# SyncE waits for the features before it issues the first transfer that clears the back matrix

## The diff under test

In the first block SyncE waits until both parts of the load of x have landed (16 counts each) before it issues the first 4 clears. The 21 others, in the next block, come after them on the same engine.

```diff
                     sp.wait_ge(s_recd, 1)
                     sp.dma_start(rec_dst.rearrange("(p j) f -> p j f", p=128), rec_d[:]).then_inc(s_rd, 16)
                     sp.wait_ge(s_blank, 1)
+                    sp.wait_ge(s_x, 32)
                     clear_back(sp, 0, FIRST_ZEROS)
                     sp.wait_ge(s_rd, 16)
```

## The program it belongs to

```python
h = jnp.maximum(_layernorm(x, axis=-1), 0.0)
x = x + _L0_gnn_ref(h, W1, a1, W2, a2, src, dst)        # two graph attention layers
h = jnp.maximum(_layernorm(x, axis=-1), 0.0)
x = x + _L1_gnn_ref(h, src, dst, iw, ow, gamma, beta,   # one gated step, sums over edges both ways
                    W_in, b_in, W_out, b_out, W_x2i, b_x2i, W_h2h)

# inside the first layer
z = jnp.einsum('ni,hoi->nho', h, W1)
e = _leaky(es[src] + ed[dst])
alpha = _segment_softmax(e, dst, n)
m = jax.ops.segment_sum(alpha[:, :, None] * z[src], dst, num_segments=n)

# inside the last one
a_in = jax.ops.segment_sum(feat_in[src] * iw[:, None], dst, num_segments=N)
a_out = jax.ops.segment_sum(feat_out[dst] * ow[:, None], src, num_segments=N)
```

## The kernel as it stood

| | |
|---|---|
| time, median of 3 | 2528.56 us (2527.43 to 2531.32) |
| profiled execution, its time | 2526.37 us |
| its span | 2524.1 us |
| mean granted TensorE clock | 0.763 |
| busy: PE, DVE, POOL, ACT | 73%, 63%, 66%, 19% |
| DMA, mean over the span | 139 GB/s |

### Its profile

One profiled execution on the slowest core, in us unless ns is written; L12 is line 12 of the kernel. 1 busy time (PEld: TensorE's weight loads), 2 busy tenths in 40 slices (PEclk: granted clock), 3 DMA queues, 4 the chain that ended last, 5 costly groups with the idle time before them and its releaser, 6 DMA issues. The chain is left out here.

```text
span 2524.1 us, 44094 instructions
## 1 busy us (share of the span) xinstructions
PE 1831.1 (73%) x8957; PEld 1212.4 (48%) x8958; DVE 1597.8 (63%) x5135; ACT 467.3 (19%) x1860; POOL 1677.5 (66%) x1759
## 2 busy tenths in 40 slices
PE   0485771776676666461788988885389999999985
PEld 0245761444444444450333333333278778778752
DVE  3498995777777777682655555556455555555556
ACT  0310001555555555000000000001100000000024
POOL 2327776777777776776777777777676666666632
PEclk9995555778777878555666555565799999999999
DMA  9946860333333332790333333332355565555523
GB/s 343 426 136 147 161 126 13 105 106 106 105 105 105 107 105 58 205 238 1 100 104 106 104 105 105 104 105 73 108 184 176 185 198 182 173 195 195 167 87 116
DMA packets 141711, 351.51 MB, mean 139 GB/s; under 512 B 40221, under 2 KB 60885, under 8 KB 135112
## 3 DMA queue, kind: packets, MB, share of 16 engines
q0 software_dynamic: 73536, 166.29, 23.0%
q1 hardware_dynamic: 58336, 175.80, 22.0%
q10 hardware_dynamic: 9738, 8.49, 1.3%
HBM read 283.63 MB, written 66.82 MB: 139 GB/s over the span
## 5 line engine op out<-in xcount | busy, mean ns | idle before, releaser
L1058 POOL DMA_INDIRECT ag_rowb<-z_tab,ag_ixb x832 | 790.1, 950 | 269.1 <-issue 222.1
L1162 DVE TENSOR_TENSOR acc<-acc,bank 125x261 f32 (+2 forms) x1248 | 526.6, 422 | 478.3 <-PE bank L1210 434.5
L1210 PE MATMUL bank<-ag_rowb,ag_selb 128*125 128x257 f32 (+1 forms) x1664 | 694.2, 516 | 120.6 <-DVE ag_selb L1142 50.8
L1210 PEld LDWEIGHTS bank<-ag_rowb,ag_selb 128*125 128x125 f32 x1664 | 346.3, 238 | 450.3 <-DVE ag_selb L1142 269.1
L1058 POOL DMA_INDIRECT ag_rowb<-h_tab,ag_ixb x416 | 400.1, 962 | 194.8 <-issue 110.2
L1485 POOL DMA_INDIRECT back<-stage_bw,stage_bp x392 | 402.6, 1027 | 133.4 <-issue 122.5
L1918 PE MATMUL bank<-hb,block_in 125*125 125x257 f32 (+1 forms) x1450 | 375.1, 381 | 35.6 <-DMA block_in<-back 35.6
L1214 PE MATMUL bank<-ag_scl,ag_selb 128*125 128x261 f32 x832 | 295.6, 511 | 50.4 <-ACT ag_scl L1078 17.1
L1918 PEld LDWEIGHTS bank<-hb,block_in 125*125 125x125 f32 (+1 forms) x1450 | 272.6, 188 | 80.3 <-DMA block_in<-back 36.4
L1214 PEld LDWEIGHTS bank<-ag_scl,ag_selb 128*125 128x125 f32 x832 | 196.2, 252 | 131.5 <-DVE ag_selb L1145 66.2
L909 PE MATMUL bank<-s_part,es_sel_o 125*128 125x100 bf16 (+1 forms) x2496 | 155.8, 234 | 117.1 <-DVE es_e L891 48.5
(11 more groups left out here) (302 smaller groups left out, 1617.4 us busy)
## 6 DMA issues: line engine op xcount, KB each, us to landing
back<-zero SPq DMA_DIRECT2D x25, 1812.5 KB, 44.4
block_in<-back SPq DMA_DIRECT2D x25, 1812.5 KB, 8.5
es_rows_l<-row_local SPq DMA_DIRECT2D x104, 256.0 KB
es_rows_o<-row_other SPq DMA_DIRECT2D x104, 256.0 KB
ag_rowb<-z_tab,ag_ixb POOLq DMA_INDIRECT x832, 2.8
ag_rowb<-h_tab,ag_ixb POOLq DMA_INDIRECT x416, 2.8
back<-stage_bw,stage_bp POOLq DMA_INDIRECT x392
gate_tab<-base_res SPq DMA_DIRECT2D x25, 250.0 KB
```

The source lines that it names most:

```text
L1058: nc.gpsimd.indirect_dma_start(rows[:, k % RB, 0:D], None, table, bass.IndirectOffsetOnAxis(ap=ix[:, k:k + 1], axis=0)).then_inc(s_rows[k ...
L1162: nc.vector.tensor_tensor(o, o, bank[k % BANKS][0:TN, 0:W], ALU.add).then_inc(s_added, 1)
L1210: nc.tensor.matmul(o[:, 0:W], sel[:, k % RING, :], rows[:, k, 0:W], start=True, stop=True).then_inc(s_product, 1)
```

## Timing with the edit

Change in run time: -0.95%.

| | before | after |
|---|---|---|
| time, median of 4 runs of each | 2527.99 us | 2504.76 us (2503.15 to 2506.55) |
| ratio, with its 95% interval | | 0.9905 (0.9884 to 0.9926) |
| span of the profiled execution | 2524.1 us | 2502.6 us |
| mean granted TensorE clock | 0.763 | 0.740 |

The kernel became 23.2 us faster by the medians; the ratio puts the gain at 0.95%. The forecast was 2488 us, with a range up to 2504.

The account below looks back on a forecast made before the run. Early on the kernel was taken as bound by the wait for x; the scatter, needing cells (149 us) and clears (152 us), would start 40 us earlier: 2528.6 - 40 = 2488.6, taken as 2488 us, range 2472 to 2504.

Parts of the forecast that it names:

- forecast saving of 40 us: First block: GpSimd's scatter would start near 152 us instead of 192.02, 40 us earlier, and all later blocks likewise.
- The wait for x bounds the start of this block: Start of first block: x nearly alone lands at about 28 us; statistics start at about 38 instead of 84.85, 45 earlier.
- GpSimd's keys cost the path a few microseconds: Between statistics and comparisons: GpSimd has some 20 us of keys to make, costing the path a few of them.
- the compared cells are ready at about 149 us: Ahead of GpSimd's scatter: the compared cells would be ready at about 149 us instead of 192.02.
- The clears that GpSimd's scatter also waits for end near 152 us: First stretch: engines full until about 145 us; giving up 2 to 3 MB between 14 and 28 us moves the clears' end.
- The scatter sets the end of the block, and what it gains arrives: End of this block: the scatter sets it; all later blocks stay as they are, 40 us earlier.
- The prediction's rival: Aggregations: two more 63 us slices granted 0.5 instead of 0.8, each giving back some 22 us; about 2532 us; no separate chance.

## Looking back

### Why the forecast saving of 40 us came to 23

**The main cause.** VectorE gets x 42.2 us earlier, but the comparison of keys behind the projection takes 14.4 us longer, because TensorE's clock falls to half ahead of it. The clock falls in a pause of 2.37 us in which TensorE waits for GpSimd's cells, a pause that the kernel before did not have. With the pause filled by unread products the comparisons took 51 us at a granted clock of 1.00; with a pause of 3.25 us put into the kernel before, they took 65.5 us at 0.50 and the kernel 16.6 us more (2542.77 beside 2526.13 us). Behind this bound stands a second one. With the pause filled alone the kernel took 2502.59 us beside 2504.76, which the runs do not tell apart, since GpSimd's scatter then waited for the last clear until 163.97 us. Only with the pause filled and 12 of the 25 clears moved behind the scatter did it start at 153.24 us.

**The wait for x bounds the start of this block: right.** The transfers of the clears had held up x until 84.85 us. With x nearly alone on the transfer engines the wait ended at about 31.6 us, where 28 was forecast, and the statistics began at 42.63, where 38 was forecast. Both misses are the landing of x, some 4 us later than its rate from 15 us on had promised; the store of the edges' records (0.8 MB) moved in the same time. The block could end only after SyncE's four clears, so that GpSimd and ScalarE began the next one 3.6 us later than before (38.78 beside 35.16 us for ScalarE). The forecast's own 38 us stood 46.9 us before 84.85, where it went on with 45.

**GpSimd's keys cost the path a few microseconds: the size was right, the consequence was missed.** Before, GpSimd made the keys while everybody waited for x. Now VectorE's statistics run beside them, and GpSimd asks for the edges' rows 22.8 us behind the first statistics (65.40 - 42.63) instead of 16.7 (101.52 - 84.85). The comparisons start 4.1 us later, counted from the statistics. VectorE is late with them: it waited 8.90 us for the edges' rows, 1.56 before, and was free only 0.97 us ahead of its first comparison, 2.89 before. GpSimd's lateness also moves the end of its work on the cells behind the end of the projection: 96.1 us against 94.3, where it had been 132.3 against 135.8. That is the pause that costs the clock. The step that failed is "the compared cells are ready at about 149 us" (the cells that GpSimd's scatter needs, behind the comparisons): it moved the comparisons as they were, at a clock of 1.00 and with the engines in the old order. They were ready at 168 us, after 69.2 us of comparisons and what follows them instead of 54.8.

**The clears that GpSimd's scatter also waits for end near 152 us: missed, by 12 us.** With the pause filled, GpSimd had its cells at 153 us but waited for the last clear until 163.97. The forecast took the clears to end at about 145 us before and to lose 2 to 3 MB of work. In the trace the clears' queue is all but empty by 140 us before (3.41 MB from 130 to 140, 0.09 MB from 140 to 145), so they took some 126 us from their first issue at 14.04. After, they start 17.6 us later and take some 132 us, although x is no longer among them. From 31.6 to 160 us the transfer engines moved 384 GB/s, where they had moved 415 from 14 to 140. Two things in the trace stand beside that: the store of the projection, issued at 94.9 us instead of 136.4, had moved 1.55 MB within the clears' time by 160 us, and in the 9 us from 117.5 the engines moved only 87 GB/s. Why they did is not settled. In the kernel after, this bound is hidden, since the cells come later still (168.29); it would take back most of what keeping the clock gives. With 12 of the 25 clears moved behind the scatter and the pause filled, the scatter started at 153.24 us, 38.8 us earlier than before, near the 40 forecast.

**The scatter sets the end of the block, and what it gains arrives: right.** The next block starts 239.3 us behind the start of the scatter before and 239.7 after. Of the 23.35 us that it starts earlier, 21.5 are left in the span. The 1.9 us between are lost late, in the last 700 us (VectorE's clearing of its sums, at 1825.78 us before and 1802.19 after, still comes 23.6 us earlier), and are not explained.

**The prediction's rival was near the cause, but at another place.** It had TensorE's granted clock fall in the late aggregations, to 2532 us. The clock did cost 14.4 us, but in the comparisons of this same block. In the 500 us behind this block it was 0.75 to 0.82, beside 0.73 to 0.82 before; from 1108 to 1708 us it was a little lower, 0.52 to 0.55 beside 0.55 to 0.59 in the same work before, without a loss of time, as the 23.6 us at 1802 us show. The rival's 22 us for a slice were not worked out either: if TensorE alone set the pace, 63 us at 0.8 would become 101 us at 0.5, 38 more. From 2504.8 us the forecast of 2488 is 17 us away, and the measured time lies 0.8 us above the range's upper end of 2504.

### What to carry to other kernels

When a change brings a stretch of work forward, look for the engines whose work was hidden in the old wait and see whether they still finish ahead of those that need them; here GpSimd came 1.8 us too late instead of 3.5 us early. A pause of TensorE of 2 to 3 us ahead of a long stretch of matmuls can cost many times its own length if the clock falls in it; here 2.37 us made the stretch behind it 14.4 us longer, and 3.25 us one 14.5 us longer. A few unread matmuls are a cheap way to find out whether it does. And where one wait is taken away, ask what the next one in line would end at: here the clears stood 10.6 us behind the cells.

### What the runs showed of the hardware that was not expected

Here a lost clock did not come back while TensorE was busy. In the kernel after, TensorE is busy 65.04 of 66 us in the comparisons and is granted 0.50 all that time; in the kernel before, the same instructions keep a clock of 1.00 although TensorE is busy only 40.98 of 52 us. The kernel before with a pause of 3.25 us put in shows the same 0.50 with hardly a transfer beside it. The Trainium skill, page "TensorE: Matmul & The Clock Gate", section "What's actually happening", has the monitor set the clock by how busy TensorE has been of late, so that activity releases it. By the busy time of the profile the measurement in these comparisons differs, and it decides here; what the monitor itself counts in them no run shows.

The granted clock in the first rows of the profile is not to be trusted by itself. In that kernel TensorE had stood idle for over 50 us ahead of the projection, and the column says 1.00; but four of its first products take 2.12 us, where later ones take 1.15 and 1.10 at the same 1.00, nearly the ratio of the two levels. That they ran at half the clock is the likely reading, and no run tests it. Timelines of TensorE in that kernel:

```profile
96.13 2.12 PE L724 MATMUL bank<-w_aug,pr_h_t 128*125 128x264 f32 x4
...
131.60 1.10 PE L724 MATMUL bank<-w_aug,pr_h_t 128*125 128x264 f32 x4
```

The transfer engines did not stay full in the kernel after, although clears were queued. In the kernel before, the slices of 5 us from 20 to 135 us are all at 413 GB/s or more. This is the same view of the kernel after, 0 to 200 us:

```profile
GB/s 81 185 115 226 349 147 235 418 373 365 447 418 431 429 405 408 433 426 432 413 354 404 398 219 84 323 425 419 348 404 422 425 346 117 2 69 288 260 153 185
DMA packets 16841, 61.91 MB, mean 310 GB/s; under 512 B 3418, under 2 KB 10820, under 8 KB 13529
```

The hole at 115 to 130 us is there in the kernel with the pause filled as well (218, 189 and 378 GB/s in the same slices). In the same time GpSimd waited 19.73 us for two small transfers of the edges' ends, 12.49 before. No run isolated its cause.
